# Biases laid as diagonal matrices, second attention's sums, diagonal and copies reordered, query sums on GpSimd, output by two queues

## The chip, the cores and the metric

One Trainium2 chip; the same program runs on its 8 cores, one batch element each, with no exchange between cores. The metric is device microseconds of the slowest core. TensorE is PE (its weight loads PEld), VectorE is DVE, ScalarE is ACT, GpSimd is POOL; SP is the engine that here only issues DMAs, and ACT issues some too.

## The reference, cut to what matters

Per core, x is [128, 128] and the context [120, 128], all f32. Six blocks follow one another, each on the layer norm of the sum so far:

```python
x = x + linear_attention(norm(x))       # 16 heads of 8, q and k through elu + 1, biases bq, bk, bv, bo
x = x + norm(xattn(ctx, norm(x), mask)) # 16 heads of 64, keys: 120 context rows (masked) and 128 own rows
x = x + experts(norm(x))                # router (bias br), 32 gated experts, top 8, and a shared one
x = x + retention(norm(x))              # 8 heads, rotated q and k, silu, decay, group norm
x = x + xattn(ctx, norm(x))             # 8 heads of 64, rotated context keys, no mask
x = x + ffn(norm(x))                    # ternary weights, gelu
```

## The kernel before, in words

Everything lies in SBUF; the program is straight-line, each engine has its instructions in a fixed order written by hand, and semaphores tie them. So an instruction that waits holds up all that is queued behind it on its engine. All weights are loaded once: SP issues x, the context, a one-row tensor of four biases (L311), the mask twice (L313), then `wo`, the value, query and output weights of the first cross attention, and the rest; ACT issues the constants, `wq wk wv`, the group matrix and the first attention's key weights (L1165 to L1169).

While a norm is being made PE runs `keep_warm` (L337): bf16 matmuls of 512 columns whose result nobody reads. The amounts are written by hand, in banks of 512 columns.

The stages, in order. **Linear attention** (L371 to L437): x's statistics on DVE (L848), the root on POOL (L1384), the norm (L850), a transpose on PE (L365), hT on DVE (L856). Between L850 and L856 DVE makes the context's statistics (L852 to L854). PE then forms k, q, v, a matmul with the row of biases behind k and behind v (`biased`, L385), DVE and ACT make elu + 1 of them (L866 to L876), PE the sum k'v (L405), DVE two masked copies (L880, L881), PE the denominator (L410) and the numerator (L412), then four of the eight parts of the context keys (L427) and the output projection (L430), whose end starts the next norm (L963). **First cross attention** (`cross(0, ...)`): queries and keys, a row maximum over a first set of scores (`guard`, L469; `maxima`, L914), a diagonal matrix of the negated maxima (L926), scores proper (`scores`), that diagonal added by a matmul (`take_off`, L514), exponentials on ACT, their sums over keys (`sums`, L524, on the sum of both parts of a unit that POOL makes at L1427, or DVE at L954 for the last unit), inverses through Ln and Exp on ACT (L1265, L1269, one buffer `inverse`), the weighted values (`weigh`), their scaling on DVE (`normalise`, L942) and the projection (`project`). **Norm and experts**: DVE's norm (L825) and, beside it, the second attention's context keys, which ACT copies out and POOL rotates (L1436, L1440). **Retention**: DVE makes sin and cos products and their sums for q and k (L1060 to L1063), ACT five silus of 512 columns, PE the scores. **Second cross attention** (`cross(1, ...)`): as the first, with two units; the second unit's sums are taken by PE from both parts (L537 to L541). **FEED**: norm, two layers, and y by one DMA on SP (L326).

Of the kernel before, what the change touches and what calls it, by code (L numbers as in the profile page):

```python
# [35 lines left out]
CORES = 8  # L36
# [23 lines left out]
def columns(*names):  # L60
# [8 lines left out]
VEC, NVEC = columns(("bq", 1), ("g_x0", 1), ("b_x0", 1), ("g_l0", 1), ("b_l0", 1), ("g_x1", 1), ("b_x1", 1), ("g_l1", 1),  # L69
# [3 lines left out]

BIAS, NBIAS = columns(("bk", D), ("bv", D), ("br", E), ("bo", D))
# [10 lines left out]

TABLES = (ACT.Silu, ACT.Ln, ACT.Gelu, ACT.Sqrt)
# [6 lines left out]
    "x_in", "con_in", "lin_in", "bias_in", "groups_in", "block_in", "ctx_in", "mask_in", "rows_in",  # L93
# [6 lines left out]
    "res_ok", "bias_ok",  # L100
# [27 lines left out]
def build_program():  # L128
# [5 lines left out]
    x_d, ctx_d, mask_d = given("x", [S, D]), given("ctx", [S2, D]), given("mask", [1, S2], U8)  # L134
    con_d, lin_d, rows_d = given("con", [128, NCON]), given("lin", [128, NLIN]), given("rows", [128, NROWS])
    bias_d = given("bias", [1, NBIAS])
    xat0_d, moe_d, down_d = given("xat0", [128, NXAT0]), given("moe", [128, NMOE]), given("down", [128, NDOWN])
# [4 lines left out]
    with ctx:  # L142
# [9 lines left out]
        bias = sb("bias_sb", [1, NBIAS])  # L152
# [7 lines left out]
        cst, cag, crstd = sb("cst", [S2, 6]), sb("cag", [S2, 2]), sb("crstd", [S2, 2])  # L160
# [33 lines left out]
        ln_sum, inverse = sb("ln_sum", [128, 2 * S]), sb("inverse", [128, 2 * S])  # L194
# [106 lines left out]
        def _(sp):  # L301
# [3 lines left out]
            def piece(tile, src, table, first, last, done):  # L305
                lo, hi = table[first][0], sum(table[last])
                sp.dma_start(tile[:, lo:hi], src[:, lo:hi]).then_inc(s[done], 16)
# [3 lines left out]
            load(bias[:], bias_d, "bias_in")  # L311
            for at in (0, HD):
                load(mrow8[at:at + 1, :], mask_d, "mask_in")  # L313
            piece(lin, lin_d, LIN, "wo", "experts", "block_in")
            piece(xat0, xat0_d, XAT0, "v", "v", "v0_in")
            piece(xat0, xat0_d, XAT0, "q", "q", "q0_in")
            piece(xat0, xat0_d, XAT0, "o", "o", "o0_in")
            piece(rows, rows_d, ROWS, "g_o0", "sinX", "rows_in")
            load(ffn[:], ffn_d, "ffn_in")
            load(xat1[:], xat1_d, "xat1_in")  # L320
            piece(moe, moe_d, MOE, "wr", "wg", "moe_in")
            piece(moe, moe_d, MOE, "wu", "wu", "up_in")
# [3 lines left out]
            sp.dma_start(y_d, y[:]).then_inc(s["out_done"], 16)  # L326
            sp.wait_ge(s["out_done"], 16)

        @block_.tensor
        def _(pe):  # L330
# [16 lines left out]
            def lay_bias(out, name, start=True):  # L347

                return mm(out, ones_f[0:1, :], part(bias, BIAS, name), start=start, stop=False, skip_group_check=True)
# [27 lines left out]
            keep_warm(BANK + 2 * S, 6)  # L377
            turn_h(LINEAR, 0)

            keep_warm(BANK, 6)  # L380
            pe.wait_ge(s["lin_in"], 16)
            pe.wait_ge(s["bias_in"], 16)
            h_ready(LINEAR)

            def biased(out, w, m, name):  # L385

                mm(out, w, m, start=True, stop=False, skip_group_check=True)
                return mm(out, ones_f[0:1, :], part(bias, BIAS, name), start=False, stop=True, skip_group_check=True)

            biased(bank(2, D), hT[:], part(lin, LIN, "wk"), "bk").then_inc(s["la_k"], 1)  # L390
            add_to(bank(1, S), part(lin, LIN, "wq"), hT[:]).then_inc(s["la_q"], 1)
            biased(bank(7, D), hT[:], part(lin, LIN, "wv"), "bv").then_inc(s["la_v"], 1)
            pe.wait_ge(s["cx_norm"], 1)
            tr(bank(4, S2), cn[:], ident[0:S2, 0:S2]).then_inc(s["cx_turned"], 1)
            lay(bank(0, D), x[:])
            lay_bias(bank(0, D), "bo", start=False)
            keep_warm(BANK + S, 6)

# [7 lines left out]
            keep_warm(BANK + 2 * S, 6)  # L406
# [8 lines left out]
            one(bank(3, 1, slice(0, S2)), mrow[0:1, :], ones_b[0:1, 0:1]).then_inc(s["mask_col"], 1)  # L415

            def context_keys(g):
                for i in range(4):
                    last = one(bank(5 + g)[:, i * S2:(i + 1) * S2], part(xat0, XAT0, "k", (4 * g + i) * 128, 128), c0T[:])
                last.then_inc(s["cx_k0"], 1)  # L420
# [18 lines left out]
            def cross(a, stage):  # L439
# [74 lines left out]
                def take_off(u):  # L514

                    n, b = unit_no(a, u), scores_bank(a, u)
                    pe.wait_ge(s["at_diag"], n + 1)
                    for h in range(2):
                        m = diag[u % 2][:].rearrange("p h q -> p (h q)")
                        last = mm(split(bank(b + h), 2), ones_r[:], wide(m[:, 2 * h * S:2 * (h + 1) * S], 2), start=False,  # L520
                                  stop=True, skip_group_check=True)
                    last.then_inc(s["at_scores"], 1)

                def sums(u):  # L524
# [5 lines left out]
                    if u < units - 1:  # L530
                        pe.wait_ge(s["at_added"], added_no(a, u) + 1)
                        parts = ((p_s, S),)
# [257 lines left out]
        def _(dve):  # L790
# [44 lines left out]
            for i, eps in enumerate((EPS, TWICE)):  # L835
                V.memset(st[i][:], 0.0)
# [702 lines left out]
```

## Time and profile before

| | |
|---|---|
| time, median of 3 runs (lowest to highest) | 105.99 us (105.98 to 106.02) |
| the profiled execution's own time | 105.07 us |
| its span on the slowest core, core 5 | 103.5 us |
| spans of the eight cores | 98.8 to 103.5 us |
| busy on core 5: PE, PEld, DVE, ACT, POOL | 94.5, 70.2, 55.5, 54.0, 17.8 us |
| share of PE in the chain that ended last | 68% |

PE's busy share of 91% holds the filler matmuls, so it tells little of what limits a stage. The chain that ended last, the granted clock and the instructions in order of time tell more, and the cores differ enough to be compared with one another.

### The profile page before, as it was taken

What the parts mean: (1) busy time and instruction counts of PE and PEld (TensorE: products, weight loads), DVE (VectorE), ACT (ScalarE), POOL (GpSimd) and SP (SyncE); (2) the same over time, 40 slices, a digit from 0 to 9 for tenths busy, and PEclk for the clock granted to TensorE, in tenths of its full rate; (3) what the DMA queues carried; (4) which work ended last, traced back from release to release, by engine and by line L of the source; (5) the groups of instructions that cost most, each with busy time, mean ns of one, the idle gap of its engine ahead of it and who ended that gap; (6) DMA issues with size and microseconds to landing.
All of it is one profiled execution on the core that took longest, in us unless ns stands there. A gap on an engine that the chain in (4) does not pass through costs nothing.

```text
span 103.5 us, 2301 instructions; the slowest of 8 cores (98.8 to 103.5 us)
## 1 busy us (share of the span) xinstructions
PE 94.5 (91%) x732; PEld 70.2 (68%) x732; DVE 55.5 (54%) x170; ACT 54.0 (52%) x122; POOL 17.8 (17%) x26
## 2 busy tenths in 40 slices
PE   4959999999999999978999998999999889988990
PEld 1326697797678687838999973958843766763670
DVE  4356213169777596555488993692474385034241
ACT  0504136974695477836477807089121644585480
POOL 5222002640153600192000001003100100400000
PEclk9999557999999999996699999999999999999997
DMA  1799999999999710000000000000000000000000
GB/s 34 131 266 216 253 385 362 303 311 305 312 353 338 252 40 0 0 6 0 0 3 0 0 0 6 0 0 0 6 0 0 0 3 0 3 0 9 0 0 25
DMA packets 2601, 10.15 MB, mean 98 GB/s; under 512 B 292, under 2 KB 1181, under 8 KB 1949
## 3 DMA queue, kind: packets, MB, share of 16 engines
q1 hardware_dynamic: 2013, 9.13, 27.9%
q10 hardware_dynamic: 576, 0.87, 4.1%
q8 instruction: 6, 0.10, 0.4%
q14 instruction: 6, 0.05, 0.2%
HBM read 9.94 MB, written 0.07 MB: 97 GB/s over the span
## 4 chain that ended last, share of the span: by engine, by line
PE 68%; DVE 10%; issue 6%; ACT 6%; DMA 5%; SPq 1%; DVEq 1%; ACTq 0%
PE psum L335 37%; DMA bias_sb<-bias 5%; PE psum L564 4%; PE psum L520 3%; PE psum L506 3%; PE psum L509 2%; PE psum L489 2%; PE psum L741 2%; PE psum L353 2%; PE psum L573 2%; PE psum L659 2%; PE psum L359 2%; DVE o_t L804 2%; PE psum L541 2%; DVE t_lt L897 1%
## 5 line engine op out<-in xcount | busy, mean ns | idle before, releaser
L335 PE MATMUL psum<-warm_b 128*128 128x512 bf16 (+2 forms) x65 | 18.6, 417 | 2.1 <-DVE warm_b L829 1.5
L335 PEld LDWEIGHTS psum<-warm_b 128*128 128x128 bf16 x65 | 6.6, 106 | 8.4 <-issue 4.6
L1156 ACT ACT_TABLE_LOAD x8 | 10.3, 1283 | 3.1 <-DVE v L843 3.0
L335 PE MATMUL psum<-hT,moe_sb 128*128 128x128 f32 x66 | 9.6, 312 | 0.0
L335 PEld LDWEIGHTS psum<-hT,moe_sb 128*128 128x128 f32 x66 | 9.2, 226 | 0.0
L1427 POOL TENSOR_TENSOR p_s<-p_c,p_l 128x512 f32<-128x512 f32 x4 | 5.1, 1276 | 16.7 <-ACT p_l L1257 13.1
L921 DVE TENSOR_REDUCE nmax<-psum 128x4 f32<-128x992 f32 x6 | 7.1, 1188 | 1.2 <-PE psum L489 1.2
L804 DVE TENSOR_TENSOR o_t<-psum,inverse 128x128 f32<-128x128 f32 x12 | 2.9, 286 | 8.1 <-ACT inverse L1269 8.1
L335 PEld LDWEIGHTS psum<-hT,xat_sb 128*128 128x128 f32 x48 | 5.6, 191 | 1.4 <-issue 1.3
L335 PE MATMUL psum<-hT,xat_sb 128*128 128x128 f32 x48 | 6.1, 280 | 0.2 <-DVE hT L1120 0.2
L1318 ACT ACTIVATE arena<-psum,con_sb 128x128 f32<-128x128 f32 x16 | 4.6, 369 | 2.7 <-PE psum L335 2.7
L804 DVE TENSOR_TENSOR arena<-psum,rows_sb 128x512 f32<-128x512 f32 (+1 forms) x7 | 4.0, 610 | 3.5 <-PE psum L721 2.1
L995 DVE SCALAR_TENSOR_TENSOR arena<-psum,con_sb,arena 128x128 f32<-128x128 f32 x16 | 4.7, 344 | 2.2 <-PE psum L335 1.5
L1400 POOL TENSOR_TENSOR wv_lo<-xat_sb,wv_hi 128x512 fp32r<-128x512 f32 x3 | 3.8, 1271 | 9.6 <-ACT wv_hi L1204 9.6
L564 PE MATMUL psum<-p_c,v_c 120*64 120x128 f32 x48 | 5.0, 281 | 0.3 <-DVE o_t L804 0.2
L506 PE MATMUL psum<-aq,ak 64*120 64x128 f32 x48 | 5.2, 289 | 0.0
L564 PE MATMUL psum<-p_l,v_l 128*64 128x128 f32 x48 | 4.8, 272 | 0.0
L506 PEld LDWEIGHTS psum<-aq,ak 64*120 64x120 f32 x48 | 3.6, 179 | 1.9 <-issue 1.9
L509 PE MATMUL psum<-aq,ak 64*128 64x128 f32 x48 | 4.7, 272 | 0.0
L1254 ACT ACTIVATE p_c<-psum,mcol 120x512 f32<-120x512 f32 x4 | 2.7, 683 | 3.5 <-PE psum L520 3.5
L804 DVE TENSOR_TENSOR diag<-con_sb,nmax 128x512 fp32r<-128x512 f32 x6 | 4.2, 693 | 0.6
L520 PE MATMUL psum<-diag,ones_r 128*128 128x512 f32 x12 | 4.4, 446 | 0.1
(239 smaller groups left out, 193.4 us busy)
## 6 DMA issues: line engine op xcount, KB each, us to landing
xat_sb<-xat SPq DMA_DIRECT2D x3, 512.0 KB, 10.2
ret_sb<-ret SPq DMA_DIRECT2D x1, 1536.0 KB, 24.5
xat_sb<-xat SPq DMA_DIRECT2D x1, 1280.0 KB, 12.3
moe_sb<-moe SPq DMA_DIRECT2D x1, 1104.0 KB, 15.2
down_sb<-down SPq DMA_DIRECT2D x1, 1088.0 KB, 21.2
moe_sb<-moe SPq DMA_DIRECT2D x1, 1024.0 KB, 17.6
rows_sb<-rows SPq DMA_DIRECT2D x1, 568.0 KB, 10.5
xat_sb<-xat ACTq DMA_DIRECT2D x1, 512.0 KB, 7.9
```

The lines of the kernel that those rows point to most:

```text
L335: return mm(out, w, m, start=True, stop=True)
L506: mm(bank(b + h, rows=slice(0, S2))[:, i * S:(i + 1) * S], ak[half, p, 0:S2], aq[half, p, :], start=(i == 0), stop=False, skip_group_check ...
L509: mm(bank(b + h)[:, (2 + i) * S:(3 + i) * S], ak[half, p, S2:KEYS], aq[half, p, :], start=False, stop=False, skip_group_check=True)
L520: last = mm(split(bank(b + h), 2), ones_r[:], wide(m[:, 2 * h * S:2 * (h + 1) * S], 2), start=False, stop=True, skip_group_check=True)
L564: last = mm(weighed_in(a, u, i)[half, :], v[a][:, 4 * u + 2 * i + h, :], p[u % 2][0:rows_, at:at + S], start=((i == 0 or u == units - 1) a ...
L804: return V.tensor_tensor(out, a, b, ALU.mult)
L921: V.tensor_reduce(out, src, AX_X, ALU.max, negate=True).then_inc(s["at_max"], 1)
L995: V.scalar_tensor_tensor(out=out, in0=up, scalar=b, in1=g, op0=ALU.add, op1=ALU.mult)\
L1156: A(warm[:, at:at + 1], ones_f[0:1, 0:1], func)
L1318: A(si[:, j, i * S:(i + 1) * S], bank(1 + j % 2)[:, i * S:(i + 1) * S], ACT.Silu, bias=vec("bg", 4 * j + i)).then_inc(s["mo_silu"], 1)
L1400: P.tensor_tensor(wv_lo[:, at], part(tile, table, "v", i * BANK, BANK), wv_hi[:, at].bitcast(F32), ALU.subtract).then_inc(s["wv_lo"], 1)
L1427: P.tensor_tensor(p_s[:], p_c[u % 2][:], p_l[u % 2][:], ALU.add).then_inc(s["at_added"], 1)
```

## The change

It touches all stages but keeps the arithmetic's plan.

- Linear attention: the biases come as columns of the constants; DVE multiplies the identity by each (`diagonal`, four times) and PE adds ones x diagonal in a full 128-row matmul ahead of k and v instead of behind them. The order on PE becomes k, v, q; the filler ahead of the transpose shrinks from 768 to 256 columns, and the fillers behind the projections and behind k'v go (a shorter one, of 512 columns, stands behind q). The context's statistics move behind hT, its transpose behind k'v, and the addition of 1 to exp(k) goes, since (exp - 1) + 1 undid itself. `q_f` stands behind `la_sums`. Three instead of four context-key parts stand ahead of the output projection, with the bias bo.
- Loads: parts of `lin`, `xat0` and `moe` are tensors of their own; the bias and one mask DMA go; SP's third issue is the 512 KB of key weights, which ACT issued before; ACT issues the mask and `wo`.
- Cross attention: `inverse` has two buffers. In the second one the order on PE is k, q | k, guard, q; DVE makes one more key copy; DVE instead of POOL adds the first unit's parts, and also adds the second unit's, whose sums PE then takes in half the matmuls; the diagonal is made and waited for in two halves.
- POOL rotates the second attention's context keys only after `mo_w`, the end of DVE's routing; it makes the retention's query sums (two operations of 256 columns) instead of DVE. In retention ACT takes the rotated q and k ahead of v, and PE the scores in that order.
- Filler: 4 to 3.5 banks ahead of two transposes, 7 to 5 ahead of FEED's.
- y is written as two halves of 64 rows, by SP and by ACT.

```diff
-            keep_warm(BANK + 2 * S, 6)
+            lay_bias(bank(2, D), b_k, 1)
+            keep_warm(2 * S, 6)
             turn_h(LINEAR, 0)
+            lay_bias(bank(7, D), b_v, 2)
+            keep_warm(S, 6)
+            pe.wait_ge(s["lin_in"], 16)
+            h_ready(LINEAR)
+            add_to(bank(2, D), hT[:], part(lin, LIN, "wk")).then_inc(s["la_k"], 1)
+            add_to(bank(7, D), hT[:], part(lin, LIN, "wv")).then_inc(s["la_v"], 1)
+            add_to(bank(1, S), part(lin, LIN, "wq"), hT[:]).then_inc(s["la_q"], 1)
             keep_warm(BANK, 6)
...
-            keep_warm(BANK + S, 6)
...
             one(bank(3, D + 1), k_f[:], v_1[:]).then_inc(s["la_kvsum"], 1)
-            keep_warm(BANK + 2 * S, 6)
+            lay(bank(0, D), x[:])
+            pe.wait_ge(s["cx_norm"], 1)
+            tr(bank(4, S2), cn[:], ident[0:S2, 0:S2]).then_inc(s["cx_turned"], 1)
...
+            lay_bias(bank(0, D), b_o, 3, start=False)
...
-            context_keys(0)
+            context_keys(0, (0, 1, 2))
             pe.wait_ge(s["block_in"], 16)
             pe.wait_ge(s["la_o"], 1)
             add_to(bank(0, D), o_T[:], part(lin, LIN, "wo")).then_inc(s["la_out"], 1)
+            context_keys(0, (3,))
             context_keys(1)
...
-                    elif a == 0:
-                        pe.wait_ge(s["at_joined"], 1)
-                        parts = ((p_t, S),)
                     else:
-                        pe.wait_ge(s["at_probs"], n + 1)
-                        parts = ((p_c[u % 2], S2), (p_l[u % 2], S))
...
+                        pe.wait_ge(s["at_joined"], a + 1)
+                        p = p_t
...
+                    queries_keys(0, ("k", "q"))
+                    queries_keys(1, "k")
+                    guard(0)
+                    queries_keys(1, "q")
...
-            keep_warm(7 * BANK, 6)
+            keep_warm(5 * BANK, 6)
             turn_h(FEED, 0)
...
+            def diagonal(out, column):
+
+                V.tensor_scalar(out[:], ident[:, 0:out.shape[1]], column, None, ALU.mult).then_inc(s["diagonal"], 1)
+
...
-                link(V.tensor_scalar(n[:], n[:], -1.0, 1.0, ALU.add, ALU.add))
...
-                    mul(diag[u % 2][:], wide(ident, 4), each(out, S)).then_inc(s["at_diag"], 1)
+                    if a == 0:
+                        mul(diag[u % 2][:], wide(ident, 4), each(out, S)).then_inc(s["at_diag"], 1)
+                    else:
+                        for h in range(2):
+                            mul(diag[u % 2][:, 2 * h:2 * h + 2, :], wide(ident, 2), each(out[:, 2 * h:2 * h + 2], S))                                .then_inc(s["at_diag"], 1)
...
+                dve.wait_ge(s["at_probs"], unit_no(a, units - 1) + 1)
+                add(p_t[:], p_c[1][:], p_l[1][:]).then_inc(s["at_joined"], 1)
...
-                    if n:
-                        act.wait_ge(s["at_normed"], pair_no(a, 2 * u))
+                    if n >= 2:
+                        act.wait_ge(s["at_normed"], 2 * (n - 1))
                     act.wait_ge(s["at_log"], n + 1)
-                    A(inverse[:], ln_sum[:], ACT.Exp, scale=-1.0).then_inc(s["at_inverse"], 1)
+                    A(inverse[u % 2][:], ln_sum[:], ACT.Exp, scale=-1.0).then_inc(s["at_inverse"], 1)
...
+            act.wait_ge(s["y_ok"], 1)
+            act.dma_start(y_d[HD:, :], y[HD:, :]).then_inc(s["out_done"], 16)
...
+            pool.wait_ge(s["mo_w"], 1)
             for i, name in ((0, "cosX"), (1, "sinX")):
                 pool.wait_ge(s["cx_k1_out"], i + 1)
...
+            pool.wait_ge(s["re_qrot"], 2)
+            for out, at, other, op in ((slice(0, 2 * S), slice(0, 2 * S), slice(2 * S, 4 * S), ALU.subtract),
+                                       (slice(2 * S, 4 * S), slice(2 * S, 4 * S), slice(0, 2 * S), ALU.add)):
+                last = P.tensor_tensor(t_rot[0][:, out], t_cos[0][:, at], t_sin[0][:, other], op)
+            last.then_inc(s["re_qsum"], 1)
```

## Rows read from the trace of the kernel before

**Rows 1.** Core spans and mean granted clock: the fastest and the two slowest cores.

```profile
core 4: 98.8 us, clock 1.000
core 5: 103.5 us, clock 0.944
...
core 7: 103.2 us, clock 0.945
```

**Rows 2.** Chain that ended last, in order: start us, us, what ran or landed.

```profile
2.03 4.96 DMA bias_sb<-bias
...
7.23 0.46 PE psum L387 x2
...
44.90 1.13 DVE xn L825
```

**Rows 3.** Core 5, linear attention in order of time: start us, us, engine, line, operation.

```profile
6.51 0.29 DVE L856 COPY hT<-psum 128x128 f32<-128x128 f32 x1
...
9.35 0.29 DVE L873 SCALAR_TENSOR_TENSOR k_f<-psum,k_n 128x128 f32<-128x128 f32 x1
...
10.50 0.75 PE L335 MATMUL psum<-v,k_f 128*128 128x129 f32 x2
...
11.79 0.77 PE L353 MATMUL psum<-q_f,kv_b 128*128 128x128 f32 x2
...
15.73 0.30 DVE L809 BATCH_NORM_STATS2 st<-psum 128x6 f32<-128x128 f32 x1 [2.00 <-PE psum L353]
```

**Rows 4.** Core 4: first projection and next statistics, in order of time.

```profile
6.36 0.46 PE L387 MATMUL psum<-lin_sb,hT 128*128 128x128 f32 x2 [0.75 <-DMA lin_sb<-lin]
...
12.85 0.30 DVE L809 BATCH_NORM_STATS2 st<-psum 128x6 f32<-128x128 f32 x1 [0.84 <-PE psum L353]
```

**Rows 5.** Core 5 by windows: length, busy PE PEld DVE ACT POOL, clock, DMA, GB/s.

```profile
10.00:12.50 2.50, 2.50 (x10) 1.59 (x10) 0.82 (x3) 0.00 (x0) 0.00 (x0) 0.50 0.94 228
45.00:47.50 2.50, 1.30 (x8) 0.68 (x7) 1.31 (x2) 0.29 (x2) 2.13 (x2) 1.00 0.03 7
47.50:50.00 2.50, 2.50 (x14) 2.50 (x14) 1.31 (x8) 2.47 (x7) 0.00 (x0) 0.50 0.00 0
...
82.50:85.00 2.50, 2.03 (x19) 1.51 (x18) 1.89 (x2) 1.40 (x4) 0.00 (x0) 1.00 0.01 3
```

**Rows 6.** Core 5, norm ahead of the experts and their end, in order of time.

```profile
43.59 2.35 POOL L1436 TENSOR_TENSOR kx<-kx,rows_sb 128x480 f32<-128x480 f32 x2 [7.49 <-ACT kx L1300]
...
46.58 0.29 DVE L983 COPY hT<-psum 128x128 f32<-128x128 f32 x1 [0.55 <-PE psum L365]
...
61.67 0.30 DVE L809 BATCH_NORM_STATS2 st<-psum 128x6 f32<-128x128 f32 x1
```

**Rows 7.** The same two DVE instructions on core 4.

```profile
43.53 0.29 DVE L983 COPY hT<-psum 128x128 f32<-128x128 f32 x1 [0.55 <-PE psum L365]
...
57.00 0.30 DVE L809 BATCH_NORM_STATS2 st<-psum 128x6 f32<-128x128 f32 x1
```

**Rows 8.** Core 5, an addition of the first attention; end of the second; last norm.

```profile
37.42 0.68 DVE L801 TENSOR_TENSOR p_t<-p_c,p_l 128x512 f32<-128x512 f32 x1
...
88.84 0.59 ACT L1257 ACTIVATE p_l<-psum 128x512 f32<-128x512 f32 x1
89.28 0.23 PEld L541 LDWEIGHTS psum<-p_s,ones_f 128*64 128x64 f32 x4 [0.24 <-issue]
...
91.81 0.42 ACT L1269 ACTIVATE inverse<-ln_sum 128x256 f32<-128x256 f32 x1 [0.33 <-DVE o_t L804]
...
92.40 0.49 DVE L804 TENSOR_TENSOR o_t<-psum,inverse 128x128 f32<-128x128 f32 x2 [0.74 <-ACT inverse L1269]
...
95.81 0.35 DVE L825 TENSOR_SCALAR xn<-res,ag,rstd 128x128 f32<-128x128 f32 x1
...
96.53 0.27 PE L365 MATMUL psum<-con_sb,xn 128*128 128x128 f32 x1
...
101.67 0.34 SPq L326 DMA_DIRECT2D y<-y_sb  x1
```

More of the change, by code:

```diff
@@ L132, in given @@
         return nc.dram_tensor(name, shape, dt, kind="ExternalInput").ap()
[L134 to L137, printed above, removed]
+    x_d, ctx_d, mask_d = given("x", [S, D]), given("ctx", [S2, D]), given("mask", [2, S2], U8)
+    con_d, rows_d = given("con", [128, NCON]), given("rows", [128, NROWS])
+    pieces = {name: given(name, [128, table[last][0] + table[last][1] - table[first][0]])
+              for name, (_, table, first, last) in PIECES.items()}
+    down_d = given("down", [128, NDOWN])
     xat1_d, ret_d, ffn_d = given("xat1", [128, NXAT1]), given("ret", [128, NRET]), given("ffn", [128, NFFN])
@@ L193, in build_program @@
         nmax = sb("nmax", [128, 2, 4])
-        ln_sum, inverse = sb("ln_sum", [128, 2 * S]), sb("inverse", [128, 2 * S])
+        ln_sum, inverse = sb("ln_sum", [128, 2 * S]), [sb(f"inverse{i}", [128, 2 * S]) for i in range(2)]
         diag = [sb(f"diag{i}", [S, 4, S], F32R) for i in range(2)]
@@ L303, in load, with piece @@
                 sp.dma_start(dst, src).then_inc(s[done], 16)
-            def piece(tile, src, table, first, last, done):
-                lo, hi = table[first][0], sum(table[last])
-                sp.dma_start(tile[:, lo:hi], src[:, lo:hi]).then_inc(s[done], 16)
+            def piece(tile, name, done):
+                _, table, first, last = PIECES[name]
+                sp.dma_start(tile[:, table[first][0]:sum(table[last])], pieces[name]).then_inc(s[done], 16)
             load(x[:], x_d, "x_in")
             load(cx[:], ctx_d, "ctx_in")
[L311 to L318, printed above, removed]
+            piece(xat0, "xat0_k", "k0_in")
+            piece(xat0, "xat0_v", "v0_in")
+            piece(xat0, "xat0_q", "q0_in")
+            piece(xat0, "xat0_o", "o0_in")
+            load(rows[:], rows_d, "rows_in")
             load(ffn[:], ffn_d, "ffn_in")
             load(xat1[:], xat1_d, "xat1_in")
-            piece(moe, moe_d, MOE, "wr", "wg", "moe_in")
-            piece(moe, moe_d, MOE, "wu", "wu", "up_in")
+            piece(moe, "moe_gate", "moe_in")
+            piece(moe, "moe_up", "up_in")
             load(down[:], down_d, "down_in")
@@ L345, in lay, with lay_bias @@
                 return mm(out, ident, what, start=start, stop=False, skip_group_check=True)
-            def lay_bias(out, name, start=True):
-                return mm(out, ones_f[0:1, :], part(bias, BIAS, name), start=start, stop=False, skip_group_check=True)
+            def lay_bias(out, what, n, start=True):
+                pe.wait_ge(s["diagonal"], n)
+                return mm(out, ones_f[:], what[:], start=start, stop=False, skip_group_check=True)
             def add_to(out, w, m):
@@ L884, in _ @@
             mul(o_T[:], bank(2, S), den[:]).then_inc(s["la_o"], 1)
+            diagonal(b_r, vec("br"))
+            for a in range(2):
+                V.tensor_scalar(gk[:, a:a + 1], vec(f"g_l{a}"), (1 + EPS) ** -0.5, None, ALU.mult)
             def ternary(i, name, steps):
@@ L1350, in _ @@
             rotated(0, "q")
+            rotated(1, "k")
             retained(0, 7)
[L1352 removed]
             retained(1, 1)
@@ L1525, in _layout @@
     out["ffn"] = pack(FFN, NFFN, up=a["L1_ffn_w_up"].T, down=pairs(a["L1_ffn_w_down"].T))
+    for name, (whole, table, first, last) in PIECES.items():
+        out[name] = np.ascontiguousarray(out[whole][:, table[first][0]:sum(table[last])])
+    for whole in ("lin", "xat0", "moe"):
+        del out[whole]
     return out
```

168 lines of the change are left out of this document (80 added, 88 removed).

## The prediction

> **What bounds the kernel now.** I read the spans of the cores first, since the metric is the slowest one. They differ by 4.7 us on the same program: core 4 needs 98.8 us with a granted clock of 1.000, core 5 needs 103.5 us with 0.944, core 7 103.2 us with 0.945 [rows 1]. So part of the time is not in the program's order but in TensorE's clock. The windows of core 5 show where: the clock stands at 0.50 (1.2 of 2.4 GHz) from 10.0 us on, and again from 47.5 us on, behind a stretch in which PE was busy 1.30 of 2.50 us [rows 5]. What a fall costs is read by comparing the same stretch on core 4, whose clock never falls. First fall: from the first projection to the next norm's statistics core 5 takes 15.73 - 7.23 = 8.50 us [rows 2, 3], core 4 12.85 - 6.36 = 6.49 us [rows 4], so 2.0 us. Second fall: from hT ahead of the experts to the statistics behind them core 5 takes 61.67 - 46.58 = 15.09 us [rows 6], core 4 57.00 - 43.53 = 13.47 us [rows 7], so 1.62 us.
>
> Then the chain that ended last. It begins with a DMA of 1.6 KB, the bias row, that takes 4.96 us and lets the first projection start at 7.23 us [rows 2]. On core 4 the same projection starts at 6.36 us and waits for `lin_sb` [rows 4], so there the biases are not last. Further on the chain holds a norm of 1.13 us [rows 2]; the same form takes 0.35 us in the last norm [rows 8]. POOL rotates context keys from 43.59 to 45.94 us right beside it [rows 6]. Near the end ACT's second inverse waits 0.33 us for DVE's `o_t`, for want of a second buffer, and the last `o_t` waits 0.74 us for that inverse [rows 8]. Everything else in the chain is mostly PE's own work, which the change orders anew but hardly shortens.
>
> **The change part by part**, on core 5, against the profiled execution's 105.07 us (span 103.5 us).
>
> Start. The bias DMA is gone; what comes last next is `lin_sb` or hT. hT's copy starts at 6.51 us, behind three DVE instructions of the context's statistics [rows 3], which the change moves behind it, so it comes earlier. `lin_sb` lets core 4 go at 6.36 us [rows 4]. But SP now issues 512 KB of key weights right behind the context, beside ACT's 192 KB of `lin`; at the 228 GB/s that core 5 moves later [rows 5] these are 2.2 us of transfers if all of it came first. So the first projection comes between 6.36 us (0.87 earlier) and 8.6 us (1.4 later). I take 6.8 us, near the row: 0.43 us gained. The first two diagonals are made on DVE while POOL makes the root, so they cost nothing unless they hold POOL up; without that cover, two norms' worth, 2 x 0.35 us [rows 8], which the lower bound has room for.
>
> Linear attention. Today k_f ends at 9.35 + 0.29 = 9.64 us, 2.41 us after the first projection, and k'v starts only at 10.50 us [rows 3], 0.86 us later, since the bias of bo and the 640 columns of filler stand ahead of it on PE. After the change the bias no longer stands between wk and k_n and one DVE operation goes, but k_f now stands behind q_n, which waits for the third projection instead of the second; I count 0.37 us. Of the 0.86 us a hand-over of some 0.15 us stays, so k'v comes 0.37 + 0.70 = 1.07 us earlier. `q_f` now stands ahead of the denominator: 0.35 us back, the price of a 128x128 DVE operation [rows 8]. From the denominator (11.79 us [rows 3]) on, PE has as many matmul pairs ahead of the output projection as before, since bo's bias replaces the fourth key part. Gain 0.72 us; between 0.4, if the context's transpose is late, and 1.2, if all of the filler's time comes back at half clock.
>
> The moved key part now stands with the other four ahead of the next norm's transpose. It is one pair of f32 matmuls, 0.46 us [rows 2], twice that at half clock, and partly covered while DVE and POOL make the norm. I take 0.2 us lost, bounds 0 and 0.5.
>
> Norm ahead of the experts. POOL now waits for `mo_w`, so it no longer runs beside the norm: 1.13 - 0.35 = 0.78 us gained, bounds 0.7 and 0.8. Behind that wait on POOL are the rotation, the bias of the retention's norm, the query sums, the low part of v and of hT. The rotation is 2.35 us for two of three operations [rows 6], some 3.6 us in all; the retention needs nothing of it, and ACT's copy of it stands behind the last silu, so I count it covered; if it came late ACT's next root would be late by the same.
>
> The rule that bears here is in the Trainium skill, "SBUF — State Buffer", section "Who interferes with whom": GpSimd and a DVE operation that uses its second port exclude one another for a whole instruction. The trace agrees, as the norm of 1.13 us ends with POOL's second operation. The same rule speaks against two other places of this change, the diagonals beside POOL's root and the query sums beside DVE's key sums; by it the sum would be 0.4 us smaller (third rival).
>
> Second fall. It comes behind a stretch of core 5 with PE busy 1.30 of 2.50 us [rows 5], most of the idle time being the wait for that norm. With 0.78 us less of it PE is busy about 2.08 of 2.50 us. The nearest stretch like that is 82.5 to 85.0 us with 2.03 us busy, and there the clock stays at 1.00 [rows 5]. So I take the second fall as gone on all cores: 1.62 us, bounds 0 and 1.62.
>
> Retention. PE is continuously at work there, so the new order of silus and scores moves no end; the query sums on POOL take 2 x 0.63 us (the rotation's 2.35 us for 960 columns [rows 6], by columns), beside DVE's key products. I count 0, bounds -0.4 and 0.2.
>
> Second cross attention. The new order on PE starts the guard sooner by little, as the second guard still waits for ACT's copy; 0. The half diagonals: PE is busy with scores when they come; 0. The second unit's sums now wait for an addition on DVE, which can start at 89.43 us when `p_l` ends and takes 0.68 us [rows 8], so 90.2 us; queued behind that wait on PE are the second unit's weighted values and the projection. Before, PE ran these sums at once, in twice as many matmuls. That about balances. What remains is ACT's 0.33 us wait for `o_t`, which two buffers take away. I take 0.35 us, bounds 0 and 0.6.
>
> Last norm. xn ends at 96.16 us and its transpose starts at 96.53 us, behind filler [rows 8]: 0.37 us, of which a hand-over stays. Two banks less give 0.2 us, bounds 0 and 0.37. The other trimmed fillers end before their norm; 0.
>
> Output. SP's issue takes 0.34 us [rows 8]; with half of the rows on each queue at most half of it, and a second semaphore path may cost as much. I take 0.1 us, bounds -0.2 and 0.2. The Trainium skill, "SBUF — State Buffer", section "Can I just issue two DMAs to hit both halves?", says no: both run on the same engines. By it only the issue is saved, or nothing.
>
> Sum: 0.43 + 0.72 - 0.2 + 0.78 + 1.62 + 0.35 + 0.2 + 0.1 = 4.0 us. The profiled execution becomes 105.07 - 4.0 = 101.1 us. The median of the runs, 105.99 us, lies 0.92 us above the profiled one; I carry that over: 102.0 us. The first fall stays in this sum: on the slowest core PE still does mainly short f32 matmuls with waits there, and with less filler than before.
>
> **The rivals.** First, the second fall stays on at least one core that has the first too. Eight cores have to escape, and the present fall is a near thing: it is on core 5 and not on core 4 for the same program. For it: the filler around it is no more than before. Against: 0.78 us more of PE's work in the same stretch. Time 102.0 + 1.6 = 103.6 us.
>
> Second, the first fall goes as well. For it: the wait of PE ahead of the first projection gets shorter, and the biases become full 128-row matmuls; core 4 escapes it already [rows 1]. Against: three fillers are gone from this stage and new waits stand behind k'v. It would give back 2.0 us: 100.0 us.
>
> Third, POOL and DVE exclude one another where the change puts them side by side, with 0.4 us lost at the root and at the key sums: 102.4 us. For it the norm's row [rows 2]; against it that most of DVE's operations there read PSUM, and none of the other rows shows a stretched one.
>
> Fourth, slower. The trimmed filler lets the clock fall at places where it holds now: behind k'v, in the new wait ahead of the second unit's sums, and ahead of FEED's transpose. Each such fall is priced like the second one, 1.6 us. It decides from the third fall that is not there today: with the second fall kept (103.6 us) and two new ones the time is 106.8 us. For it: PE's new waits stand where the clock is held by little work, 2.03 of 2.50 us [rows 5]; against: all these waits are below 0.8 us.
>
> **How the numbers follow.** Forecast 0.47 (102.0 us, by its own bounds 100.9 to 103.2 us), second fall stays 0.22, first fall goes 0.13, exclusion 0.10, slower 0.08. The range of 99.8 to 104.0 us takes in all but the last and the tails of the others. A measurement of this kernel can tell some 0.2% (0.2 us) from no change. Faster 0.89, same 0.03, slower 0.08.
>
> **What would show it.** The clock of all cores: at most one fall each, none behind 40 us. The first projection at about 6.8 us on core 5, with `lin_sb` as its releaser. The norm ahead of the experts at 0.35 us. From hT to the statistics behind the experts 13.5 us on all cores. No wait of ACT's second inverse for `o_t`. FEED's transpose right behind its norm. It is wrong if a core falls twice, if `lin_sb` lands later than 7 us, or if PE waits over 0.7 us for the second unit's addition.

## The result and the profile after

The changed kernel needs 102.86 us, the median of its runs (102.63 to 103.33), against 105.98 us (105.96 to 106.02) for the kernel before on the same chip: a ratio of 0.971, with a 95% interval of 0.967 to 0.975. The forecast was 102.0 us, with a range of 99.8 to 104.0 us. The profiled execution took 102.67 us, 2.40 us less than that of before, where the sum of the terms had said 4.0 us. Here and below, executions in which one die ran slower than the other, or whose time lies over 1.5% above the fastest of the kernel, are left out of the ratios, but not of the medians and of the counts of cores.

The spans and granted clocks of the changed kernel's cores, which answer to [rows 1]:

```profile
core 0: 98.1 us, clock 1.000
core 1: 101.1 us, clock 0.960
...
core 3: 100.7 us, clock 0.957
...
core 5: 98.3 us, clock 1.000
```

Two of eight cores fall in their clock, 1 at 11.0 us and 3 at 10.1 us; before, six fell at 8 to 10 us, and four fell at 44 to 51 us. The windows of core 1, the slowest (length, busy time of PE, PEld, DVE, ACT, POOL, then the granted clock, the DMA share and GB/s), which answer to [rows 5]:

```profile
8.50:11.00 2.50, 1.59 (x11) 1.28 (x11) 1.49 (x7) 0.87 (x3) 0.63 (x3) 1.00 0.94 286
11.00:13.50 2.50, 2.12 (x10) 1.87 (x10) 0.56 (x4) 0.74 (x4) 0.00 (x0) 0.51 1.02 336
...
16.00:18.50 2.50, 2.50 (x7) 0.94 (x5) 0.32 (x1) 2.17 (x5) 0.47 (x1) 0.63 1.02 346
...
45.00:47.50 2.50, 1.80 (x14) 1.43 (x13) 0.92 (x4) 1.05 (x3) 0.00 (x0) 1.00 0.00 0
47.50:50.00 2.50, 2.50 (x25) 2.50 (x24) 2.16 (x14) 2.44 (x9) 0.00 (x0) 1.00 0.00 0
```

The first fall is there, a microsecond later than on core 5 before; the second is gone, on this core and on all others. PE's busy time alone does not tell which core falls. In the 2.5 us around this norm it was 1.29 or 1.30 us on all eight cores before, on the four that fell and on the four that held; here are core 4, which held, and below it core 5, which fell:

```profile
41.93:44.43 2.50, 1.29 (x8) 0.67 (x7) 1.34 (x2) 0.30 (x1) 2.16 (x2) 1.00 0.03 7
44.43:46.93 2.50, 2.50 (x24) 2.50 (x24) 1.73 (x11) 2.46 (x7) 0.00 (x0) 1.00 0.00 0
```

```profile
44.98:47.48 2.50, 1.30 (x8) 0.68 (x7) 1.33 (x2) 0.30 (x1) 2.15 (x2) 1.00 0.03 7
47.48:49.98 2.50, 2.50 (x14) 2.50 (x14) 1.31 (x8) 2.46 (x7) 0.00 (x0) 0.50 0.00 0
```

In the changed kernel it is 1.80 us on all eight (1.81 us on one), less than the 2.08 us that the prediction counted on, and all hold. The norm in it, on DVE of core 1 (start us, us, operation, idle time before and its releaser):

```profile
44.90 0.35 DVE L818 TENSOR_SCALAR xn<-res,ag,rstd 128x128 f32<-128x128 f32 x1 [0.70 <-ACT rstd L1174]
45.80 0.29 DVE L992 COPY hT<-psum 128x128 f32<-128x128 f32 x1 [0.55 <-PE psum L369]
...
61.47 0.29 DVE L1063 COPY hT<-psum 128x128 f32<-128x128 f32 x1 [0.55 <-PE psum L369]
```

Read the two slowest cores side by side, before (core 5) and after (core 1), by the start of one instruction at each stage:

| | before | after | gained in the stage |
|---|---|---|---|
| first projection | 7.23 | 6.90 | 0.33 |
| k'v | 10.50 | 8.71 | 1.46 |
| statistics behind the output projection | 15.73 | 14.22 | -0.28 |
| first query of cross attention | 18.87 | 18.87 | -1.51 |
| hT ahead of the experts | 46.58 | 45.80 | 0.78 |
| hT ahead of the retention | 63.87 | 61.47 | 1.62 |
| hT of the second cross attention | 79.77 | 77.38 | -0.01 |
| hT of the last stage | 96.91 | 94.01 | 0.51 |
| issue of y | 101.67 | 98.8 | -0.03 |
| end of the span | 103.5 | 101.1 | -0.47 |

From the first query to y everything came within 0.1 us of the forecast. Ahead of it 1.8 us are won by k'v, more than the 1.50 us forecast up to there (0.43 and 1.07 us), and all of it is lost again before the first query. PE of core 1 in that stretch, which answers to [rows 3]:

```profile
6.90 0.68 PE L357 MATMUL psum<-lin_sb,hT 128*128 128x128 f32 x4 [0.20 <-DVE hT L855]
...
8.71 0.46 PE L337 MATMUL psum<-v,k_f 128*128 128x129 f32 x2 [0.69 <-DVE k_f L866]
...
10.20 0.46 PE L357 MATMUL psum<-q_f,kv_b 128*128 128x128 f32 x2 [0.70 <-DVE q_f L876]
...
13.35 0.77 PE L357 MATMUL psum<-lin_sb,o_T 128*128 128x128 f32 x2 [0.38 <-DMA lin_sb<-lin_out]
13.91 2.33 PE L337 MATMUL psum<-c0T,xat_sb 128*128 128x120 f32 x10
16.03 1.91 PE L337 MATMUL psum<-xat_sb,c0T 128*120 128x512 f32 x2
17.74 0.33 PE L369 MATMUL psum<-con_sb,xn 128*128 128x128 f32 x1
```

The output projection (L357, 13.35 us) waits for `lin_out`. The fall, from 11.0 to 17.4 us, now lies over the five key pairs and the first 512 value columns (1.91 us; 1.02 us on core 0, whose clock holds), and PE is busy without a gap from the output projection to the first query. So what was won ahead of that wait ends in it.

It is not the fall alone. PE of the changed kernel's core 0, whose clock holds, and of core 4 before, from the output projection to the first query:

```profile
12.22 0.46 PE L357 MATMUL psum<-lin_sb,o_T 128*128 128x128 f32 x2 [0.41 <-DMA lin_sb<-lin_out]
...
15.78 0.46 PE L337 MATMUL psum<-hT,xat_sb 128*128 128x128 f32 x2
```

```profile
12.35 0.39 PE L353 MATMUL psum<-lin_sb,o_T 128*128 128x128 f32 x2
...
15.82 0.35 PE L335 MATMUL psum<-hT,xat_sb 128*128 128x128 f32 x1
```

From the first projection to the first query the cores that hold their clock need 9.5 to 9.7 us before and 9.5 to 10.0 us after: no gain either. PE waits for `lin_out` on seven of eight cores, 0.27 to 0.95 us. In the chain that ended last, by engine, the DMA's share is nearly all that piece (9.68 us from 3.44 us on):

```profile
PE 63%; DMA 10%; DVE 9%; ACT 6%; issue 6%; ACTq 2%; DVEq 0%
```

At the other end, the output of core 1 (durations of the two issues in ns, and the landing):

```profile
L1391 ACTq DMA_DIRECT2D y<-y_sb x1: 569/569/569, 98.8 to 98.8; - x1
L328 SPq DMA_DIRECT2D y<-y_sb x1: 529/529/529, 98.8 to 98.8; - x1
...
DMA to landing us min/median/max: 1.8/1.9/2.0
```

Each issue of 64 rows takes longer than the one issue of 128 rows did, 0.34 us [rows 8].

### The profile page after: what moved, and what is told of

The parts are those of the page before. It is cut to its first block, busy times and chain, and to the rows that moved or that the text cites. A ratio compares the mean times of both kernels' runs of the same rounds, so it can differ in the third digit from the quotient of the medians.

```text
span 101.1 us, 2296 instructions; the slowest of 8 cores (98.1 to 101.1 us)
## 1 busy us (share of the span) xinstructions
PE 90.0 (89%) x722; PEld 66.9 (66%) x722; DVE 56.1 (55%) x177; ACT 53.4 (53%) x121; POOL 17.9 (18%) x27
## 4 chain that ended last, share of the span: by engine, by line
PE 63%; DMA 10%; DVE 9%; ACT 6%; issue 6%; ACTq 2%; DVEq 0%
PE psum L337 35%; DMA lin_sb<-lin_out 10%; PE psum L557 4%; PE psum L519 3%; PE psum L505 3%; PE psum L566 2%; PE psum L508 2%; PE psum L488 2%; PE psum L734 2%; PE psum L653 2%; PE psum L363 2%; PE psum L369 1%; DVE t_lt L898 1%; PE psum L715 1%; PE psum L703 1%
## 5 line engine op out<-in xcount | busy, mean ns | idle before, releaser
L337 PE MATMUL psum<-warm_b 128*128 128x512 bf16 (+2 forms) x59 | 15.8, 395 | 1.7 <-DVE warm_b L822 1.5
L337 PEld LDWEIGHTS psum<-warm_b 128*128 128x128 bf16 x59 | 5.8, 102 | 7.5 <-issue 4.2
L337 PE MATMUL psum<-hT,moe_sb 128*128 128x128 f32 x66 | 8.0, 277 | 0.0
L337 PEld LDWEIGHTS psum<-hT,moe_sb 128*128 128x128 f32 x66 | 7.6, 192 | 0.0
L1443 POOL TENSOR_TENSOR p_s<-p_c,p_l 128x512 f32<-128x512 f32 x3 | 3.8, 1277 | 10.9 <-ACT p_l L1272 8.5
L1453 POOL TENSOR_TENSOR kx<-kx,rows_sb 128x480 f32<-128x480 f32 x2 | 2.4, 1204 | 14.8 <-DVE w L1041 14.8
L797 DVE TENSOR_TENSOR diag<-con_sb,nmax 128x512 fp32r<-128x512 f32 (+1 forms) x8 | 4.3, 558 | 0.6
```

Source lines behind the costliest of these rows:

```text
L337: return mm(out, w, m, start=True, stop=True)
L797: return V.tensor_tensor(out, a, b, ALU.mult)
L1443: P.tensor_tensor(p_s[:], p_c[u % 2][:], p_l[u % 2][:], ALU.add).then_inc(s["at_added"], 1)
```

## The experiments

Two theories stood at the start. One: the missing 1.6 us of the sum lie in three places, the split output, `lin_out` and the clock, and the two later gains (norm and second fall) hang on POOL's one wait. The other: the start is bound by PE's own work under the fall, whatever the DMAs do, and the second fall went by chance. Other chips were met in the three groups of runs; each is compared with its own runs of the kernel before (106.28, 106.12 and 105.25 us).

**One output DMA.**

```
-  sp.dma_start(y_d[0:HD, :], y[0:HD, :]); act.dma_start(y_d[HD:, :], y[HD:, :])
+  sp.dma_start(y_d, y[:])
```

> The changed kernel with its output written by one DMA of 128 rows on SP again, nothing else. Theory: the two issues of 64 rows, 0.57 us on ACT and 0.53 us on SP, and landings of 1.8 to 2.1 us cost the end 0.5 us (2.42 us from y to the end of the span, against 1.92 us before). Then y to the end becomes 1.9 us on all cores, the issue 0.34 us, and the time 102.86 - 0.5 = 102.4 us. Rival: the end is set by what comes behind the DMA, whatever its form; then 2.4 us stay and the time is 102.9 us.

102.53 us (ratio 0.967, 0.949 to 0.985; too wide for 0.5 us), but the end of each core tells it. Core 1:

```profile
L328 SPq DMA_DIRECT2D y<-y_sb x1: 343/343/343, 98.3 to 98.3; - x1
...
DMA to landing us min/median/max: 1.6/1.6/1.6
```

From the issue to the end of the span it is 1.8 to 1.9 us on all eight cores, against 2.3 to 2.4 us in the changed kernel. The split costs 0.5 us.

The same run shows something else. Five of its eight cores fall, and these five are the ones on which PE waits over 1.3 us in this stretch; the three others wait at most 0.8 us at once. DVE of core 5, which falls, and of core 6, which doesn't:

```profile
9.39 0.36 DVE L875 TENSOR_SCALAR kv_b<-lin_sb,psum 128x128 f32<-128x128 f32 x1 [1.09 <-DMA lin_sb<-lin_groups]
...
9.12 0.35 DVE L875 TENSOR_SCALAR kv_b<-lin_sb,psum 128x128 f32<-128x128 f32 x1 [0.24 <-PE psum L337]
```

and PE of core 5:

```profile
10.25 0.46 PE L357 MATMUL psum<-q_f,kv_b 128*128 128x128 f32 x2 [1.60 <-DVE q_f L876]
```

So `lin_groups` is late too, on ACT's queue beside SP's key weights. Core 3 of the changed kernel has the same wait (1.31 us) and falls. It is no strict rule: core 1 of the changed kernel falls with waits of 0.7 us, and in the kernel before cores 2, 6 and 7 fell with no wait over 0.5 us from 6 us on. The three cores that hold here are not all fast either: core 2 needs 100.5 us (last section). And on core 4 the wait is one for `lin_qkv`, which lets the first projection start only at 7.87 us: the collision that the prediction priced at the start does come, on one core of the 16 profiled with these loads.

**Earlier lin_out.**

```
   load(cx[:], ctx_d, "ctx_in")            # SP
+  piece(lin, "lin_out", "block_in")
   piece(xat0, "xat0_k", "k0_in")
...
-  piece("lin_out", "block_in")            # ACT
```

> The changed kernel with lin_out (wo and experts, 80 KB) issued on SP behind the context and ahead of the key weights, instead of last on ACT. Theory: lin_out lands 11.8 to 13.1 us only because it stands behind 512 KB of key weights; ahead of them it lands below 9 us, PE's wait for it at the output projection (0.27 to 0.95 us on seven of eight cores) goes, a core whose clock holds gets 0.3 to 0.9 us faster, and a core with the fall 0.4 us: 102.5 us. Rival: the wait only moves, to o_T (the denominator's inverse) or to the key weights, which land later by 80 KB, 0.3 us: then below 0.2 us, 102.8 us.

101.18 us, with single runs from 99.27 to 102.72 us, against 106.28 us: more than either theory said, but too spread for a ratio. The issues of `lin` in this kernel (core 0: KB, us from issue to landing), and below them those of the changed kernel (core 1):

```profile
lin_sb<-lin_out SPq DMA_DIRECT2D x1, 80.0 KB, 4.0
lin_sb<-lin_groups ACTq DMA_DIRECT2D x1, 64.0 KB, 4.2
```

```profile
lin_sb<-lin_out ACTq DMA_DIRECT2D x1, 80.0 KB, 9.7
...
lin_sb<-lin_groups ACTq DMA_DIRECT2D x1, 64.0 KB, 7.1
```

The wait for `lin_out` is gone on all cores, and `lin_groups`, whose place was not touched, lands 2 to 3 us earlier as well, since 80 KB now stand ahead of the key weights. The first query starts at 14.97 us on core 0. And the clock holds: over the four executions 2 of 32 cores have a mean granted clock below 0.985, against 15 of 32 in the changed kernel and 14 of 32 with one output DMA and the late pieces, on the same chip as here. As two pieces came earlier with one edit, it doesn't tell which of them the clock hung on. The Trainium skill, "DMA: Bandwidth & Descriptors", section "Queues, rings and completion order", states that a DMA engine takes turns between the queues packet by packet; from that I infer that small rows on one queue get the lesser share beside rows of 4 KB on another. The trace is in line with it, 64 KB need 7.1 us beside them and 4.2 us ahead of most of them, but does not test it: that more bytes stand beside the piece would give the same direction.

**Filler in the waits.**

```
-  keep_warm(BANK, 6)         # behind the three projections
+  keep_warm(3 * BANK, 6)
...
+  keep_warm(3 * BANK, 6)     # behind the context's transpose
```

> The changed kernel with 1024 columns more of filler behind the first three projections (1536 in all) and 1536 columns behind the context's transpose, in PE's waits for k_f (0.69 us) and q_f (0.70 us). Theory: the fall of the clock at 11 us on cores 1 and 3 comes from these waits; with them filled no core falls, and the slowest core needs about 99 us, the time 100.6 us. Rival: the kernel before had more filler there and six cores fell, so filler doesn't decide: two or more cores still fall, and the filler behind the transpose lies in the way by up to 0.2 us: 102.9 to 103.1 us.

102.29 us, between the two (without one run of 109.92 us, 101.42 to 102.36 us). The profiled execution has two falls, on cores with waits of 1.22 and 1.27 us for `lin_out`, which the filler doesn't reach; a third core holds with 1.34 us. Over the four executions 8 of 32 cores lie below 0.985, against 14 of 32 with one output DMA on the same chip. Filler at these places may help, but alone it doesn't decide.

**Biases on one row.**

```
-  return mm(out, ones_f[:], what[:], ...)
+  return mm(out, ones_f[0:1, :], what[0:1, :], ...)
```

> The changed kernel with each of its four bias matmuls on one row (ones of one partition by row 0 of the diagonal) in place of 128 rows, so that the biases are left out of the result but for one column; everything else and all waits stay. Theory: what lets the clock hold on six cores where it fell on six before is that the bias matmuls use all 128 rows; then with one row five or more cores fall at 9 to 11 us again, and the slowest core stays near 101 us, time 102.9 us. Rival: the number of rows is of no account, and the waits and their place decide: two or three cores fall, as in the changed kernel.

Five cores fall in the profiled execution (103.15 us), from 11.7 to 13.9 us on. Over its four executions (103.15 to 112.87 us) 16 of 32 cores lie below 0.985, against 14 of 32 with full rows in the run of the one output DMA on the same chip. The number of rows is not shown to matter.

**POOL's wait alone, on the kernel before.**

```
+  pool.wait_ge(s["mo_w"], 1)
   for i, name in ((0, "cosX"), (1, "sinX")):
```

> The kernel before with POOL's wait for mo_w ahead of the rotation of the context keys, and nothing else of the change. Theory: this one line gives both gains around the experts. The norm ahead of them ends in 0.35 us instead of 1.13 us (0.78 us on all cores), and no core falls in its clock at 44 to 51 us any more, so that from hT to the statistics behind the experts every core needs 13.5 us (1.62 us less on the cores that fall today). Time 105.98 - 0.78 - 1.62 = 103.6 us. Rival: the second fall went for another reason (the layout, the first fall's place); then it stays on at least one core and the time is 105.2 us.

104.1 us against 106.12 us (ratio 0.985, 0.973 to 0.997). The interval takes in both the theory's gain of 2.4 us and the rival's of 0.8 us, so the stages have to decide. DVE of core 0:

```profile
46.20 0.35 DVE L825 TENSOR_SCALAR xn<-res,ag,rstd 128x128 f32<-128x128 f32 x1 [0.70 <-ACT rstd L1163]
47.10 0.29 DVE L983 COPY hT<-psum 128x128 f32<-128x128 f32 x1 [0.55 <-PE psum L365]
...
62.77 0.29 DVE L1054 COPY hT<-psum 128x128 f32<-128x128 f32 x1 [0.55 <-PE psum L365]
```

The norm takes 0.35 us on every core, and from hT to hT all eight need 15.66 or 15.67 us; before, four needed 17.29 us. One line gives both gains. It is borne out by the other runs: in the twelve profiled executions with this wait all 96 cores need 15.66 or 15.67 us, in the two without it 5 of 16 need 17.29 us.

**The changed kernel without that wait.**

> The changed kernel without POOL's wait for mo_w ahead of the rotation. Theory: the norm ahead of the experts goes back from 0.35 to 1.13 us on every core, and with it the second fall comes back on two to four cores at 44 to 51 us, which then need 17.3 us from hT ahead of the experts to hT ahead of the retention, against 15.67 us on the others. Rival: the norm is slow again but no core falls, since the stages around it are otherwise arranged now; 15.67 us on all cores.

104.55 us (the kernel before on this chip: 105.25 us). The norm is back at 1.12 us on all cores; one core, 7, falls behind it:

```profile
42.50:45.00 2.50, 1.02 (x6) 0.57 (x5) 1.40 (x2) 0.37 (x1) 2.22 (x2) 0.98 0.00 0
45.00:47.50 2.50, 2.50 (x13) 2.50 (x14) 1.31 (x8) 2.27 (x6) 0.00 (x0) 0.50 0.00 0
```

It needs 17.29 us from hT to hT, the others 15.66 to 15.67 us. The theory's direction holds, its number (two to four cores) doesn't. PE is busy for 1.02 or 1.03 us of these 2.5 us on all eight, and seven hold. The norm is paid on every core, the fall only where it comes.

**Query sums on DVE again.**

```
-  if kind == "q":
-      continue
...
-  (POOL's two query sums)
```

> The changed kernel with the retention's two query sums on DVE again, ahead of the key products, instead of on POOL. Theory: PE is continuously busy in the retention, so the sums are off the path; from hT to XATT1's norm the stage keeps its 17.2 us from the statistics on, within 0.2 us, and DVE's key products keep their duration. Rival: POOL's sums hold up DVE's key products beside them; then those get shorter by some 0.4 us together and the stage by 0.4 us.

From hT of the retention to hT behind it each core needs 16.22 us, against 15.91 us in the changed kernel and 15.90 us in the kernel before. Both theories missed it: on DVE the sums cost 0.31 us now (104.28 us, against 106.12 us for the kernel before). ACT shows why:

```profile
64.77 0.63 ACT L1355 ACTIVATE arena<-arena 128x512 f32<-128x512 f32 x1 [0.53 <-DVE arena L794]
65.30 1.07 ACT L1360 ACTIVATE r_v<-psum 128x512 f32<-128x512 f32 x2
```

DVE's key sums now end 0.75 us later, ACT's second rotated silu waits for them, and in the new order the silus of v stand behind it: they start 6.52 us behind hT, against 5.88 us in the changed kernel. The port does show, off the path: DVE's first key sum takes longer beside POOL (changed kernel's core 1, first line) than without (this kernel's core 7, both sums; least, median and most ns):

```profile
L1073 DVE TENSOR_TENSOR arena<-arena x1: 544/544/544, 65.7 to 65.7; 128x256 f32<-128x256 f32 x1
```

```profile
L1071 DVE TENSOR_TENSOR arena<-arena x2: 425/426/426, 61.8 to 63.9; 128x256 f32<-128x256 f32 x2
```

The second cross attention is 0.35 us longer in this run too, as `p_t` starts 0.45 us behind `p_l` instead of 0.10 us, with nothing in the trace between them. That is not explained.

**Early lin_out and one output DMA together.**

> The changed kernel with both edits together: lin_out on SP ahead of the key weights, and the output by one DMA of 128 rows. Theory: the two are independent, at the two ends of the kernel. On a core that holds its clock 97.3 us of span become 96.8 us; with the waits for lin_groups and lin_out short, at most one core falls, at 99.4 - 0.5 = 98.9 us. Time 98.4 us where none falls, 100.5 us where one does. Rival: falls are as frequent as in the changed kernel; then the slowest core stays at 100.6 us and the time is 102.2 us.

100.17 us against 106.12 us (ratio 0.948, 0.941 to 0.956). 39 of 48 cores need 96.5 to 97.3 us; 3 fall below 0.985, and 6 need 97.9 to 100.4 us with a granted clock of 1.00 (last section). The one that falls in the profiled execution, core 5, waits 1.52 us for q_f again, as its `lin_groups` lands only 7.2 us after its issue: with `lin_out` early this piece is no longer always late, but can be. Putting it ahead of the key weights too was not tried.

**The same with filler at the start and in the waits.**

```
-  keep_warm(6 * BANK, 6)     # at the start
+  keep_warm(7 * BANK, 6)
...
-  keep_warm(2 * S, 6)        # behind the key bias
...
   keep_warm(2 * BANK, 6)     # behind the projections, and behind the context's transpose
```

> As the one before, with filler at places where PE waits: 512 columns more at the start (in place of 256 behind the key bias), 512 more behind the first projections, 1024 behind the context's transpose. Theory: the filler covers PE's gaps ahead of the first projection, in which a core can stay at half of the rate, and half of its waits for k_f and q_f (0.69 and 0.80 us), so that no core falls: 98.4 us in all runs. Rival: waits of 0.7 to 0.8 us are not what lets the clock fall, filler changes nothing but stands in the way: 98.5 to 100.7 us, as without it or up to 0.2 us more.

99.08 us, 98.73 to 99.71 us: a ratio of 0.941 (0.934 to 0.948), with no core of 48 below 0.985; 3 of 48 against 0 of 48 is too few to call the filler the reason. Two of the cores:

```profile
core 0: 97.0 us, clock 1.000
core 1: 97.2 us, clock 0.998
```

**The fourth key pair ahead of the output projection again**, on that version.

> The version with early lin_out, one output DMA and more filler (99.08 us), with the fourth key pair ahead of the output projection again, as in the kernel before. Theory: on a core that holds its clock PE reaches the projection just as o_T is ready (11.51 against 11.36 us), so the pair put back delays the projection, the norm and the first query by 0.25 us: 99.3 us. Rival, the prediction's term: behind the projection the pair lies in the way of the next norm's transpose and costs 0.2 us there; putting it back gains 0.2 us: 98.9 us.

98.85 us (ratio 0.938, 0.931 to 0.944), the same within the intervals. From the first projection to the first query six cores need 8.82 to 8.95 us, against 8.64 to 8.76 us on seven cores without (8.63 to 8.77 us on the same chip, in the next run): the pair put back costs 0.1 us, less than half of what the theory said, and the prediction's term had the wrong sign.

**The last sums by PE**, on that version, in eight matmuls from `p_c` and `p_l`.

> The same version with the second cross attention's last sums made by PE from both parts, in eight matmuls, as in the kernel before, in place of DVE's addition and four matmuls; the two inverse buffers stay. Theory, the prediction's: it about balances; PE starts 0.84 us earlier and needs some 0.65 us more, so that from hT of XATT1 to hT of FEED the stage takes 16.45 to 16.64 us against 16.64 us, and the time is 98.9 to 99.1 us. Rival: the addition costs what PE waits for it, 0.65 us; then the stage takes 16.0 us and the time is 98.4 us.

98.37, 98.57 and 99.41 us (ratio 0.937, 0.929 to 0.945). PE of core 0, and below it the same place with the addition:

```profile
83.37 0.65 PE L540 MATMUL psum<-p_c,ones_f 120*64 120x256 f32 x4
83.83 0.63 PE L540 MATMUL psum<-p_l,ones_f 128*64 128x256 f32 x4
```

```profile
84.47 0.65 PE L338 MATMUL psum<-p_t,ones_f 128*64 128x256 f32 x4 [0.66 <-DVE p_t L795]
```

The stage from hT to hT takes 16.31 to 16.38 us, against 16.62 to 16.70 us. The result lies between the theories: the addition costs 0.35 us. The stage shows it; the times alone are too close.

**The start's filler without that in the waits.**

> Early lin_out and one output DMA, with the filler at the start (512 columns more there, 256 fewer behind the key bias) but without the filler in the waits for k_f and q_f. Theory: the start's filler ends the cores that run at half of the rate into the first attention with a granted clock of 1.00 (spans of 98 to 100.4 us), and the filler in the two waits ends the falls at 11 us; so here one core in about eight still falls, in some of the runs, and the time is 99.1 to 100.2 us. Rival: the start alone does both, 99.1 us and no fall in any run.

98.91 us (ratio 0.940, 0.933 to 0.947); one core of 48 falls (98.3 us), and one stays slow with a granted clock of 0.99 (100.8 us). No difference from the version with all filler can be told.

## Why the prediction was right, and where its steps were not

The sign was right, the time lay in the range, and the two largest terms were right. Two terms failed, linear attention with the moved key part (-0.33 us on the slowest cores instead of 0.52) and the output (about -0.5 us instead of 0.1), and a part of a third, that the second unit's addition balances. That the number came as near as 0.86 us is partly luck: an error of the other sign stood beside them.

- *Norm ahead of the experts, 0.78 us*, and *second fall, 1.62 us*: as forecast to the hundredth, and shown by the one-line run. The second fall was the nearest call of the prediction (22% for its staying). It went on all eight cores. Its reason, more of PE's work in the stretch, was mis-sized (1.80 us busy, not 2.08) and does not part the cores that fell before from those that held; that the shorter norm ends the fall is shown, why is open.
- *Linear attention, 0.72 us, and the moved key part, -0.2 us*: here it failed. Up to k'v the step was even too careful. But the sum priced PE's order alone and let every DMA but `lin_qkv` arrive in time. The change moves `lin_out` and the mask behind `lin_groups` on ACT's queue and puts the 512 KB of key weights on SP's, right behind the context; `lin_groups` then lands 7.1 us after its issue on the slowest core, instead of 5.3 us, and `lin_out` 9.7 us, instead of 7.5 us. The prediction named that collision, and priced it for the first projection only. Where the clock holds, the gain went into the waits for `lin_out`; where it falls, also into PE's work at half clock. The runs give the price: with `lin_out` early, and `lin_groups` with it, the stretch from the first projection to the first query falls from 9.5 to 8.7 us on cores that hold their clock, so the 0.72 us were there to be had. The key part itself was a gain of 0.1 us.
- *Start, 0.43 us*: 0.33 us between the slowest cores. On core 1 hT came last, not `lin_sb`; on core 4 it was `lin_sb`, at 6.80 us. Core 5, for which the step was worked out, started at 6.43 us; the eight cores lie between 6.04 and 6.90 us.
- *First fall kept on the slowest core*: right, by two cores in eight. The rival that it goes was true of six cores in that execution, and the experiments brought it near to true for all: with the late pieces early, 2 of 32 cores fell. Earlier pieces did more than filler (8 of 32). What makes one core fall and another hold is not shown.
- *Retention, 0*: right as a sum of two parts. The new order with the sums on DVE loses 0.31 us, through ACT, and the sums on POOL give it back.
- *Second cross attention, 0.35 us, and last norm, 0.2 us*: 0.51 us together. That the addition "about balances" was wrong by 0.35 us; PE's wait of 0.65 us for it was just inside the bound set. The two buffers, the new order and the shorter filler gave the rest, 0.86 us by difference; no run parts them. ACT's second inverse starts at 89.53 us, 0.10 us behind its logarithm, and no longer waits for `o_t`.
- *Output, 0.1 us gained, bounds -0.2 and 0.2*: it cost 0.5 us. The step counted half of an issue of 0.34 us for half of the rows; an issue of 64 rows beside another took 0.53 to 0.57 us, and landed after 1.8 to 2.0 us instead of 1.6 us. The Trainium skill, "SBUF — State Buffer", section "Can I just issue two DMAs to hit both halves?", was quoted for no gain. By that rule the split gains no speed. The trace agrees and goes further: it lost 0.5 us.
- *The carry-over, 0.92 us* from the profiled execution to the median: it was 0.19 us after the change. The sum was 1.6 us too large, and this 0.73 us made good nearly half of it. A distance between one execution and the median is no constant of the program to be carried.
- The *slower* rival was right in one place: the two falls that are left lie behind k'v, the first place that it named, and core 1 held there before. That the trimmed filler let them come is not shown. In the new wait for the second unit's addition and ahead of FEED's transpose the clock holds on all eight cores. The *exclusion* rival found one stretched operation, DVE's key sum (0.54 against 0.43 us), off the path.

## What to carry to other kernels

When transfers change their queue, write down for each small one what stands ahead of it and beside it, and price its first reader, not only the largest or the first. A gain ahead of a late transfer's reader goes into the wait for that transfer. Where the clock falls on some cores, look first for a late wait before the fall: here one DMA issued earlier took the share of low-clock cores from nearly half to 2 of 32. An output of 128 rows was 0.5 us cheaper here as one DMA than as two.

## What the runs showed that was not expected

PE's rate can be half with the granted clock at 1.00. In the run of the one output DMA, PE's pair for k'v takes 0.77 us on core 2 and 0.46 us on core 0, though neither has a window below 1.00:

```profile
9.44 0.77 PE L337 MATMUL psum<-v,k_f 128*128 128x129 f32 x2 [0.38 <-DVE k_f L866]
...
8.59 0.46 PE L337 MATMUL psum<-v,k_f 128*128 128x129 f32 x2 [0.69 <-DVE k_f L866]
```

Core 0 starts at this rate too (0.65 us for a pair at 5.32 us) and leaves it by 7.3 us (0.39 us); core 2 keeps it from its first instruction to some 16.5 us and needs 100.5 us. The changed kernel has it too. Its core 6, with a granted clock of 1.000, keeps that rate until some 10.9 us and needs 99.2 us:

```profile
9.25 0.77 PE L337 MATMUL psum<-v,k_f 128*128 128x129 f32 x2 [0.38 <-DVE k_f L866]
...
10.95 0.46 PE L357 MATMUL psum<-q_f,kv_b 128*128 128x128 f32 x2 [0.31 <-DVE q_f L876]
```

In its run of 102.63 us the slowest core, with 101.0 us, has a granted clock of 0.990; that run has no trace, so whether it is such a core is open. So the clock's row alone doesn't show all slow cores; the durations of equal instructions do. Spans over 100 us with a granted clock of 0.99 or 1.00 came on two of 48 cores without the start's additional filler (early `lin_out`, one output DMA), and on none and one of 48 with it: too few to tell, so their cause is open. Part of what the slowest core of the changed kernel loses may lie here and not in the falls.
